# Last layer: eight expert projections summed on VectorE and transposed once, stores by batch, one product for the gates' column sums

### What is the reference?

```python
def _L3_ffn_ref(x, gate_weight, experts):          # x: b, n=1024, d=128
    m = n // e                                     # 128 tokens for each of 8 experts
    gate_logits = jnp.einsum('bhnd,hde->bhne', xh, gate_weight)
    t = jnp.log(jnp.clip(gate_logits, 1e-6))
    for _ in range(8):
        t = t - jax.nn.logsumexp(t, axis=-2, keepdims=True)
        t = t - jax.nn.logsumexp(t, axis=-1, keepdims=True)
    gates = jnp.exp(t)
    vals, idx = jax.lax.top_k(jnp.swapaxes(gates, -1, -2), m)
    ...
    outputs = jnp.einsum('ebhmi,ehio->ebhmo', routed, expert_w) * gate_values
    return jnp.zeros((n, 128)).at[idx].set(outputs)
# the end of the program
t = t + _L3_ffn_ref(_ln_t(t), gate_weight, experts)
x = _from_tokens(t, x)
```

### What does the change do?

In the Sinkhorn loop VectorE first adds the gates over the eight tiles into `part` (128 x 64), and one product of `ones` with `part` gives the column sums. In `routed_experts` ScalarE scales the eighth expert's part from PSUM, VectorE adds the other seven by a chain of seven dependent multiply-adds on 128 x 128, and TensorE transposes the sum once; TensorE reads `t.xn` directly instead of a copy; two projections run ahead, and the 64 tiles are written out in full instead of in a loop of four passes. SyncE stores a batch when its two halves are added.

```diff
@@ sinkhorn_gates, TensorE
                 for n in range(SINKHORN):
-                    pe.wait_ge(step, n + 1)
-                    for j in range(NT):
-                        mm_ = pe.matmul(c_ps[:, 0:B, :], ones[:, :], gate[:, j, :, :], start=j == 0, stop=j == NT - 1)
-                    mm_.then_inc(colsum, 1)
+                    pe.wait_ge(tiles_added, n + 1)
+                    pe.matmul(c_ps[:, 0:B, :], ones[:, :], part[:, :, :], start=True, stop=True).then_inc(colsum, 1)
@@ sinkhorn_gates, VectorE
                 for n in range(SINKHORN):
+                    dve.wait_ge(step, n + 1)
+                    dve.tensor_reduce(part[:, :, :], gate[:, :, :, :].rearrange("p j b e -> p b e j"), AX_X, ALU.add
+                                      ).then_inc(tiles_added, 1)
                     dve.wait_ge(colsum, n + 1)
...
-                    dve.wait_ge(step, n + 2)
@@ routed_experts
-            @block.gpsimd
-            def _(pool):
-                def body(b, i):
-                    pool.wait_ge(mm_y, NT * (b + 1))
-                    pool.sem_inc(woke, 1)
-                    pool.tensor_copy(xb[i][:, :], t.xn[:, bass.ds(b * T, T)]).then_inc(copied, 1)
-                pairs(pool, body)
+            @block.sync
+            def _(sp):
+                for b in range(B):
+                    sp.wait_ge(added, 2 * (b + 1))
+                    sp.dma_start(out[b], t.resid[:, b * T:(b + 1) * T]).then_inc(stored, 16)
+                sp.wait_ge(stored, 16 * B)
 
             @block.tensor
             def _(pe):
...
-                    for e in range(NEX):
-                        mm = pe.matmul(z_ps[j // 4][:, (j % 4) * P:(j % 4 + 1) * P], prod[j % 2][:, e, :], t.mat("ident"),
-                                       start=e == 0, stop=e == NEX - 1)
-                    mm.then_inc(mm_z, 1)
...
+                def project(n):
+                    if n >= 2:
+                        pe.wait_ge(step, STEPS * (n - 1))
+                        pe.wait_ge(last_done, n - 1)
                     for k in range(2):
-                        mm = pe.matmul(y_ps[j % 2][:, 4 * k:4 * k + 4, :], xb[i][:, j * P:(j + 1) * P],
+                        mm = pe.matmul(y_ps[n % 2][:, 4 * k:4 * k + 4, :], t.xn[:, n * P:(n + 1) * P],
                                        f.experts[:, 4 * k:4 * k + 4, :], start=True, stop=True)
                     mm.then_inc(mm_y, 1)
...
+                def turn(n):
+                    pe.wait_ge(step, STEPS * (n + 1))
+                    if n % 4 == 0 and n >= 8:
+                        pe.wait_ge(added, n // 4 - 1)
+                    pe.transpose(z_ps[n // 4 % 2][:, n % 4 * P:(n % 4 + 1) * P], comb[n % 2][:, :], t.mat("ident")
+                                 ).then_inc(mm_z, 1)
+
+                project(0)
+                project(1)
+                for n in range(TILES_ALL):
+                    if n + 2 < TILES_ALL:
+                        project(n + 2)
+                    turn(n)
+
+            @block.scalar
+            def _(act):
+                for n in range(TILES_ALL):
+                    b, j = n // NT, n % NT
+                    act.wait_ge(mm_y, n + 1)
+                    if n >= 2:
+                        act.wait_ge(step, STEPS * (n - 2) + 1)
+                    act.activation(last[n % 2][:, :], y_ps[n % 2][:, NEX - 1, :], ACT.Copy,
+                                   scale=f.weight[:, j, b, NEX - 1:NEX]).then_inc(last_done, 1)
 
             @block.vector
             def _(dve):
...
-                        dve.tensor_tensor(prod[j % 2][:, :, :], y_ps[j % 2][:, :, :],
-                                          w.unsqueeze(2).to_broadcast([P, NEX, P]), ALU.mult).then_inc(prod_done, 1)
...
+                def combine(n):
+                    b, j = n // NT, n % NT
+                    c = comb[n % 2]
+                    dve.wait_ge(last_done, n + 1)
+                    if n >= 2:
+                        dve.wait_ge(mm_z, n - 1)
+                    for e in range(STEPS):
+                        if e:
+                            dve.wait_ge(step, STEPS * n + e)
+                        dve.scalar_tensor_tensor(c[:, :], y_ps[n % 2][:, e, :], f.weight[:, j, b, e:e + 1],
+                                                 c[:, :] if e else last[n % 2][:, :], ALU.mult, ALU.add).then_inc(step, 1)
...
+                for n in range(TILES_ALL):
+                    combine(n)
+                    if n % 4 == 0 and n:
+                        add(n // 4 - 1)
+                add(TILES_ALL // 4 - 1)
```

More of the change, by code:

```diff
@@ L2233, in sinkhorn_gates @@
         rcol = sb("rcol", [P, B, NEX])
+        part = sb("part", [P, B, NEX])
         rsum = sb("rsum", [P, NT, B])
@@ L2248, in sinkhorn_gates @@
         g_ps = ctx.enter_context(nc.psum_tensor("k_g", [BE, T], F32))
-        loaded, const, mm, step, colsum, turned, picked, chain, back = (
-            sem("loaded"), sem("const"), sem("mm"), sem("step"), sem("colsum"), sem("turned"), sem("picked"), sem("chain"), sem("back"))
+        loaded, const, mm, step, colsum, turned, picked, chain, back, tiles_added = (
+            sem("loaded"), sem("const"), sem("mm"), sem("step"), sem("colsum"), sem("turned"), sem("picked"), sem("chain"), sem("back"),
+            sem("tiles_added"))
         with nc.Block() as block:
@@ L2346, in _, with routed_experts @@
                 dve.tensor_tensor(f.weight[:, :, :, :], chosen[:, :, :, :], rest[:, :, :, :], ALU.mult)
[L2349 to L2356, removed]
+def routed_experts(nc, t, f, out):
+    TILES_ALL = B * NT
     with ExitStack() as ctx:
@@ L2367, in routed_experts @@
         ctx.callback(sem.give_back)
-        xb = [sb(f"xb{i}", [P, T]) for i in range(2)]
-        prod = [sb(f"prod{i}", [P, NEX, P]) for i in range(2)]
+        comb = [sb(f"comb{i}", [P, P]) for i in range(2)]
+        last = [sb(f"last{i}", [P, P]) for i in range(2)]
         y_ps = [psum(f"y{i}", [P, NEX, P]) for i in range(2)]
         z_ps = [psum(f"z{i}", [P, HALF]) for i in range(2)]
-        copied, mm_y, prod_done, mm_z, added, woke = (
-            sem("copied"), sem("mm_y"), sem("prod_done"), sem("mm_z"), sem("added"), sem("woke"))
+        mm_y, last_done, step, mm_z, added, stored = (
+            sem("mm_y"), sem("last_done"), sem("step"), sem("mm_z"), sem("added"), sem("stored"))
@@ L2374, in routed_experts @@
+        STEPS = NEX - 1
         with nc.Block() as block:
-            @block.gpsimd
-            def _(pool):
-                def body(b, i):
-                    pool.wait_ge(mm_y, NT * (b + 1))
-                    pool.sem_inc(woke, 1)
-                    pool.tensor_copy(xb[i][:, :], t.xn[:, bass.ds(b * T, T)]).then_inc(copied, 1)
-                pairs(pool, body)
+            @block.sync
[4 more added lines that the diff above has]
+                sp.wait_ge(stored, 16 * B)
@@ L2413, in _ @@
             @block.vector
             def _(dve):
[L2415 to L2423, removed]
-                        dve.tensor_tensor(prod[j % 2][:, :, :], y_ps[j % 2][:, :, :],
-                                          w.unsqueeze(2).to_broadcast([P, NEX, P]), ALU.mult).then_inc(prod_done, 1)
-                        if j == 5:
-                            add(b, 0)
-                    add(b, 1)
@@ L2437, with add @@
+                def add(q):
+                    dve.wait_ge(mm_z, 4 * (q + 1))
+                    r = t.resid[:, q * HALF:(q + 1) * HALF]
+                    dve.tensor_tensor(r, z_ps[q % 2][:, :], r, ALU.add).then_inc(added, 1)
+                for n in range(TILES_ALL):
[3 more added lines that the diff above has]
+                add(TILES_ALL // 4 - 1)
 class RoutedTensors:
@@ L2442, in __init__, with layer3_ffn @@
         self.weight = ctx.enter_context(nc.sbuf_tensor("r_weight", [P, NT, B, NEX], F32))
-def layer3_ffn(nc, t, io):
+def layer3_ffn(nc, t, io, out):
     with ExitStack() as ctx:
@@ L2448, in layer3_ffn @@
         sinkhorn_gates(nc, t, f)
[L2449 to L2458, removed]
+        routed_experts(nc, t, f, out)
 class Tensors:
@@ L2507, in build @@
         token_norm(nc, t, "n5", "eps5")
-        layer3_ffn(nc, t, io)
-        store_result(nc, t, out)
+        layer3_ffn(nc, t, io, out)
 def constants():
```

### What did one profiled run look like?

One profiled execution on the slowest core, in us unless ns is written; L12 is line 12 of the kernel. 1 busy time (PEld: TensorE's weight loads), 2 busy tenths in 40 slices (PEclk: granted clock), 3 DMA queues, 4 the chain that ended last, 5 costly groups with the idle time before them and its releaser, 6 DMA issues. The chain is left out here.

```text
span 4425.6 us, 133748 instructions
## 1 busy us (share of the span) xinstructions
PE 3569.1 (81%) x55247; PEld 2263.7 (51%) x55247; DVE 3069.9 (69%) x7658; ACT 1871.3 (42%) x4391; POOL 1101.2 (25%) x1955
## 2 busy tenths in 40 slices
PE   5999999997698406776468999998689999985398
PEld 1222222222366403443347788876377888765276
DVE  7777777764766522333678999997789999973643
ACT  1655656663344002223346655553366655542000
POOL 1000000000000572332026553332165443320000
PEclk6999999998799558998559999998599999995599
DMA  6022232200000211113100000000000000001000
GB/s 132 16 36 49 50 50 50 50 7 6 1 1 15 81 50 39 50 47 92 67 7 9 14 9 9 9 5 6 6 10 9 14 9 6 6 10 42 0 0 38
DMA packets 89311, 122.12 MB, mean 28 GB/s; under 512 B 16020, under 2 KB 59929, under 8 KB 88432
## 3 DMA queue, kind: packets, MB, share of 16 engines
q1 hardware_dynamic: 75632, 90.65, 8.5%
q0 software_dynamic: 13088, 23.06, 1.8%
HBM read 69.65 MB, written 45.04 MB: 26 GB/s over the span
## 5 line engine op out<-in xcount | busy, mean ns | idle before, releaser
L2055 ACT ACTIVATE s_E<-s_Y,s_M 128x9 f32<-128x9 f32 (+38 forms) x2048 | 656.5, 392 | 627.3 <-DVE s_M L1968 625.0
L343 DVE TENSOR_REDUCE half_max<-bm 128x1 f32<-128x512 f32 x1024 | 652.9, 685 | 221.8 <-PE bm L264 217.8
L1869 PE MATMUL g_x<-s_ik,s_iqm 128*32 128x1 f32 (+63 forms) x16384 | 673.5, 280 | 26.4 <-DVE g_o L1951 11.6
L455 ACT ACTIVATE E<-sc 128x1024 f32<-128x1024 f32 x512 | 521.3, 1025 | 349.5 <-PE sc L278 338.5
L1963 DVE SCALAR_TENSOR_TENSOR s_Y<-s_Y,g_x 128x9 f32<-128x9 f32 (+38 forms) x2048 | 578.1, 282 | 47.3 <-PE g_x L1869 1.4
L1881 PE MATMUL g_p<-mats,s_E 128*128 128x128 f32 x3072 | 449.1, 283 | 42.4 <-ACT s_E L2055 38.8
L264 PE MATMUL bm<-ks,qs 96*128 96x512 bf16 x1024 | 413.7, 406 | 73.4 <-DVE half_max L343 42.2
L1869 PEld LDWEIGHTS g_x<-s_ik,s_iqm 128*32 128x32 f32 x16384 | 392.1, 116 | 152.2 <-issue 75.4
L1881 PEld LDWEIGHTS g_p<-mats,s_E 128*128 128x128 f32 x3072 | 339.6, 144 | 110.1 <-ACT s_E L2055 66.3
L264 PEld LDWEIGHTS bm<-ks,qs 96*128 96x128 bf16 x1024 | 99.0, 97 | 545.5 <-DVE half_max L343 458.6
L1968 DVE TENSOR_REDUCE s_M<-s_Y 128x4 f32<-128x8 f32 (+56 forms) x512 | 351.0, 686 | 0.3
(11 more groups left out here) (352 smaller groups left out, 5455.1 us busy)
## 6 DMA issues: line engine op xcount, KB each, us to landing
d_parts<-parts SPq DMA_DIRECT2D x8, 1536.0 KB, 5.9
qs<-d_parts SPq DMA_DIRECT2D x96, 128.0 KB, 8.4
ks<-d_parts SPq DMA_DIRECT2D x96, 128.0 KB, 11.6
me_xg<-d_xs SPq DMA_DIRECT2D x144, 65.0 KB, 1.8
mc_yb<-d_ys SPq DMA_DIRECT2D x8, 1024.0 KB
resid<-in_x SPq DMA_DIRECT2D x8, 512.0 KB, 8.3
rden<-d_den POOLq DMA_DIRECT2D x16, 256.0 KB, 3.7
m_w_gu<-in_gate_up SPq DMA_DIRECT2D x1, 4096.0 KB, 12.3
```

The source lines that it names most:

```text
L343: dve.tensor_reduce(half_max[n // SETS % 2][:, idx // 2, idx % 2:idx % 2 + 1], bm[n % 2][:, :], AX_X, ALU.max).then_inc(max_done, 1)
L455: act.activation(E[:, G % 2, h, :], sc[n % 2][:, :], ACT.Exp, scale=0.25).then_inc(exp_done, 1)
L1869: mm = pe.matmul(x_ps[u % 3][32 * b:32 * (b + 1), rho % 2, 0:n + 1], iqm[n // WINDOW % 2][:, b, x0:x0 + D, :], s.ik[:, b, rho, 0:n + 1], s ...
L2055: act.activation(E[:, m % 2, rho, 0:m + 1], Y[:, D * (m % YR) + rho, 1:2 + m], ACT.Exp, bias=M[:, D - 1 + D * m + rho:D + D * m + rho]).th ...
```

### What were the times without the change?

| what | value |
|---|---|
| median of 3 runs | 4431.47 us |
| the profiled execution: its time, its span | 4427.38 us, 4425.6 us |
| granted TensorE clock over the span (1 is 2.4 GHz) | 0.883 |
| busy over the span: PE, PE weight load, DVE, ACT, POOL | 81%, 51%, 69%, 42%, 25% |
| first product of `routed_experts`, last add to the residual | 4184.4 us, 4412.12 us |
| stores of the output begin | 4413.5 us |
| busy from 4250 to 4350 us: PE, DVE, ACT | 100.0 us, 39.95 us, 0.0 us |
| granted clock from 4250 to 4350 us | 1.00 |

### What was expected?

The prediction took TensorE to bound the expert loop before the change, and VectorE's chain, nearly tied with the PSUM ring, after it. Its terms summed as 4431 - 60 - 14 - 7 = 4350 us; it forecast 4352 us, 4335 to 4392 eight times in ten.

### What happened to the run time?

Run time went down by 1.6%.

The changed kernel took 4361.92 us (median, 4357.64 to 4367.63); beside it the kernel before took 4432.33 us (4424.26 to 4435.53). The ratio is 0.9843, 95% interval 0.9825 to 0.9862, so 61 to 78 us faster.

A forecast was written before the change was run, and what follows sets the result against it.

The forecast's parts named there:

- TensorE bounds the loop of the kernel before: Expert loop, last 240 us: TensorE busy without a gap, 3.5 us a tile for 64 tiles, half projections, half turnings.
- VectorE takes over at 2.55 us a tile: Expert loop: with the sum on VectorE, 2.55 us a tile, 163 us, and 5 us for a low-clock start: 60 us less.
- the 284 ns: Expert loop: time of a 128 x 128 multiply-add elsewhere; with about 30 ns for each dependence, seven take 2.2 us.
- multiply-adds of 350 ns: Expert loop: the case of slower multiply-adds on VectorE, with which the kernel would end at 4380 us.
- The ring of two buffers: Expert loop, two PSUM buffers: projection, ScalarE and hand-overs about 2.6 us, then VectorE's 2.2 us, for two tiles: 2.4 us each.
- Column sums by one product: Sinkhorn rounds: a reduce and one product replace a 3.8 us wait, 1.8 us less in each of eight rounds, 14 us.
- stores batch by batch: End of the kernel: of about 12 us of stores only the last batch's stays, about 5 us: 7 us less.
- The way to the other side: Expert loop: TensorE, busy some 80%, may get 1.2 GHz; 64 tiles take 262 us, kernel 4445 us; one chance in twelve.
- The sum: Whole kernel: gains of 60, 14 and 7 us taken from 4431 us give 4350 us.

### Why was the prediction right, and where it was off?

**The main cause.** The kernel is 61 to 78 us faster mainly because TensorE, which set the pace of the expert loop with 3.5 us a tile, no longer sums the eight experts. With the sum put back on TensorE, as eight products a tile, and everything else left changed, the loop took 227.9 us in place of 179.1, against 228.4 before: 48.8 us of the gain. The column sums by one product give 15.9 us and the stores beside the loop 9.4 us in the traces; with these two undone and only the experts changed, the kernel was still 51 to 65 us faster than before, its loop at 179.6 us.

**TensorE bounds the loop of the kernel before, at 3.5 us a tile: right.** It was busy for 100.0 of 100 us there, and gapless again with the sum put back on it.

**VectorE takes over at 2.55 us a tile and the loop loses 60 us: right in mechanism, short in size.** A tile took 2.58 us, and 2.72 us with its share of the add, and the loop lost 49.3 us. The term that was mis-sized is the multiply-add, taken as 284 ns and 30 ns for the dependence. It lasted 351 ns, and a dependent one started 386 ns after the one before, so the 35 ns of the dependence were nearly right and the operation was not. The row behind the 284 ns had a constant as its scalar operand, while the new chain reads a weight for each partition: with a constant put in, the operation lasted 291 ns and the step 326 ns, near the 314 ns of the sum. The trace of the kernel before had a row of the right kind too, a multiply-add of the same size in its mixture of experts that reads a weight for each partition, at 347 ns:

```profile
L1592 DVE SCALAR_TENSOR_TENSOR mc_z<-mc_yb,m_weight,mc_z 128x128 f32<-128x128 f32 x64 | 17.5, 347 | 18.3 <-ACT mc_z L1576 18.3
```

The prediction said that multiply-adds of 350 ns would end at 4380 us. They lasted that long and the kernel ended at 4361.92 us, so part of the closeness is luck: two errors the other way made up for 18 us. The 2.55 us a tile had 0.15 us in it beyond VectorE's own work, for a ring that doesn't bind. And the first multiply-add of a tile waits for nothing in the tile before, so it started 0.26 us after the last one and not 0.386 us. Together that is 0.28 us a tile, 18 us over 64 tiles.

**The ring of two buffers costs nearly as much as the chain: right, and it doesn't bind.** Projections, ScalarE and hand-overs in two PSUM buffers were ready just as VectorE was (4203.21 and 4203.26 us in the trace). With three buffers the loop took 179.4 us, so the chain alone sets 2.58 us.

**Column sums by one product 14 us less, stores batch by batch 7 us less: right, both a little low.** In the traces the eight rounds lost 15.9 us and the end of the kernel 9.4 us. The reduce over the eight tiles took 1.01 us, inside the 0.7 to 1.3 us given, and the wait for the product 0.8 us, where about 1 us was given. The last batch's store and the end took 3.4 us in place of about 5.

**The way to the other side, a less busy TensorE that is granted 1.2 GHz and a slower kernel: didn't happen.** TensorE was busy for 126.2 of 167 us of the loop and was granted 1.00, which is 2.4 GHz. The loop began at the low clock, 0.50 as in the Sinkhorn rounds; its first two projections took 6.35 us together, the later ones 2.0 us each.

**The sum.** The four stretches of the last block lost 15.9 + 1.7 + 49.3 + 9.4 = 76.3 us in the traces; they stand against 81 predicted and 61 to 78 timed. The 1.7 us between the gates and the first expert product weren't predicted. They go with GpSimd's copy of the tokens: before its first expert product TensorE was idle for 7.1 us until the first copy was done, and for 5.6 us in the changed kernel, and this stretch took 57.2 to 57.3 us in every kernel without copies, that with the sum back on TensorE too. The stages ahead of the last block, whose code is the same, moved by up to 23 us between profiles, most of it in the first attention stage, and nothing here says why.

### What carries over to other kernels?

When a sum is moved from the engine that sets the pace to an idle one, cost a chain there by the start-to-start time of dependent operations with the same kinds of operands, not by the busy time of a look-alike: here 386 ns against 284. A row that reads the same kinds of operands may stand elsewhere in the trace, as the one of 347 ns did. Then look for a second sum to alternate with, since independent operations overlapped: it brought the loop from 179.1 to 157.1 us with the same number of multiply-adds. And when two limits tie in a trace, the wait that is shown last doesn't tell which of them binds; widen one, as three buffers did here.

### What did the runs show of the hardware?

- VectorE's operations overlap when they don't wait for each other. On 128 x 128 in fp32 each lasted about 345 ns and the next started 0.26 us after it; waiting for the one before made that 0.386 us. The kernel before showed it too: eight independent multiply-adds of its mixture of experts, 347 ns each, took 2.18 us together, (2.18 - 0.347) / 7 = 0.26 us a step, as this row of its timeline has it.

```profile
2100.39 2.18 DVE L1592 SCALAR_TENSOR_TENSOR mc_z<-mc_yb,m_weight,mc_z 128x128 f32<-128x128 f32 x8
```

- The Trainium skill, "VectorE: DVE Perf Modes", section "The DRAIN you can't avoid", says that eight copies took as long with a semaphore after each as with one only after the last, and that an operation that isn't held starts earlier than the flush of the pipe would let it. The traces here agree with the second: without a wait for the one just before, a multiply-add of 0.34 us started 0.26 us after it. No run here repeats the copies, but for these small multiply-adds the wait wasn't free: a step cost 0.12 us more with it.
- The Trainium skill, "VectorE: DVE Perf Modes", section "The TRN2 errata — SBUF-src ops pay a fixed extra latency per instruction", gives (N + 151) / 0.96 ns for an fp32 addition of two tensors of N columns. By it 128 columns would take an estimated 291 ns. The multiply-add with a constant factor took 291 ns; with a factor for each partition it took 351.
- The reduce over the gates took 1011 ns where the elements it adds lie 64 apart, and 686 ns where they are neighbours, for the same 128 x 512 input.
